# Wider TensorE tiles in three Fourier stages of an FNO tower, with the weight loads and one transpose round moved

**Trace summary.** The page is one execution under the profiler, slowest core; times in us unless marked ns, Lnnn a source line. Parts: engine busy times, 40 slices in busy tenths (PEclk is TensorE's granted clock), DMA queues, the critical chain, the costliest instruction groups (busy, mean ns, idle before and its releaser), DMA issues.

```text
span 1914.8 us, 152102 instructions
## 1 busy us (share of the span) xinstructions
PE 1698.5 (89%) x69122; PEld 1317.9 (69%) x69122; DVE 1082.3 (57%) x1709; ACT 1055.7 (55%) x1932; POOL 491.0 (26%) x661
## 2 busy tenths in 40 slices
PE   5799999997999989979998899799999995777695
PEld 5678878996788789968887899688865452333242
DVE  2556664554566645546665455466640006999658
ACT  1367774443677744436776354377777785333312
POOL 6133345001333430013335200133320001355100
PEclk8899998998999999999999999899999997999798
DMA  5545566665799966658999556399986560000000
GB/s 115 107 168 193 192 232 225 237 238 140 282 356 356 355 226 233 243 145 326 352 354 349 198 222 255 140 332 353 356 319 217 205 225 0 1 0 0 0 1 22
DMA packets 92570, 395.76 MB, mean 207 GB/s; under 512 B 29776, under 2 KB 46288, under 8 KB 46544
## 3 DMA queue, kind: packets, MB, share of 16 engines
q1 hardware_dynamic: 74064, 260.43, 39.7%
q10 hardware_dynamic: 18432, 134.23, 18.1%
HBM read 256.21 MB, written 138.41 MB: 206 GB/s over the span
## 4 chain that ended last, share of the span: by engine, by line
PE 77%; DVE 11%; issue 6%; DMA 2%; ACT 2%; POOL 0%; DVEq 0%; SPq 0%; POOLq 0%; ACTq 0%
PE ps_p L120 33%; PE ps_q L120 29%; PE ps_q L366 5%; DVE z_buf L959 4%; PE ps_q L529 3%; PE ps_p L529 3%; DMA xt_scratch<-px_buf 2%; DVE px_buf L956 2%; PE ps_p L871 1%; PE ps_p L833 1%; ACT px_buf L468 1%; PE ps_q L149 1%; DVE px_buf L1020 1%; DVE yt L377 0%; DVE px_buf L1010 0%
## 5 line engine op out<-in xcount | busy, mean ns | idle before, releaser
L344 POOL COPY t_in<-modes 128x200 f32 (+1 forms) x264 | 134.3, 541 | 988.5 <-PE ps_q L366 506.9
L399 DVE COPY z_buf<-ps_q 128x512 f32<-128x512 f32 x384 | 242.1, 684 | 222.1 <-PE ps_q L120 222.0
L377 DVE COPY yt<-ps_q 64x320 f32<-64x320 f32 x528 | 255.1, 483 | 96.0 <-PE ps_q L366 90.5
L120 PE MATMUL ps_q<-tabs,yt 64*40 64x64 f32 x16384 | 268.7, 222 | 27.2 <-issue 12.2
L468 ACT ACTIVATE px_buf<-ps_p 128x512 f32<-128x512 f32 x512 | 264.5, 603 | 38.2 <-PE ps_p L120 35.5
L120 PE MATMUL ps_p<-tabs,z_buf 40*64 40x64 f32 x16384 | 272.4, 221 | 9.8 <-issue 9.8
L377 ACT COPY yt<-ps_q 64x320 f32<-64x320 f32 x528 | 222.6, 422 | 103.8 <-PE ps_q L366 99.3
L120 PEld LDWEIGHTS ps_q<-tabs,yt 64*40 64x40 f32 x16384 | 252.4, 117 | 34.5 <-issue 34.5
L120 PEld LDWEIGHTS ps_p<-tabs,z_buf 40*64 40x64 f32 x16384 | 254.0, 135 | 19.1 <-issue 10.4
L366 PEld LDWEIGHTS ps_q<-tabs,t_in 64*128 64x128 f32 x2640 | 95.9, 140 | 123.0 <-issue 123.0
L120 PE MATMUL ps_p<-tabs,px_buf 64*64 64x40 f32 (+1 forms) x8448 | 138.3, 229 | 13.4 <-issue 13.4
(11 more groups left out here) (213 smaller groups left out, 2431.9 us busy)
## 6 DMA issues: line engine op xcount, KB each, us to landing
px_buf<-xt_scratch SPq DMA_DIRECT2D x182, 1024.0 KB, 6.0
xt_scratch<-px_buf ACTq DMA_DIRECT2D x128, 1024.0 KB, 4.8
z_buf<-xt_scratch SPq DMA_DIRECT2D x48, 1024.0 KB, 5.8
w_raw<-in_sw SPq DMA_DIRECT2D x16, 400.0 KB, 10.2
px_buf<-in_x SPq DMA_DIRECT2D x4, 768.0 KB, 9.0
xr_scratch<-z_buf SPq DMA_DIRECT2D x2, 768.0 KB, 7.9
xr_scratch<-g_b SPq DMA_DIRECT2D x2, 768.0 KB, 8.9
z_buf<-xr_scratch SPq DMA_DIRECT2D x64, 24.0 KB
```

The lines of the kernel that those rows point to most:

```text
L120: return pe.matmul(*a, skip_group_check=True, **k)
L344: nc.gpsimd.tensor_copy(turned[:, 0, :, :, r], src[:, :, :, r]).then_inc(s["t_in_ready"], 1)
L377: last = copy(dst[:, :, v].rearrange("p o (r x) -> p o r x", r=2), src[:, 16 * e:16 * e + 16, :, 0:KEPT // 2])
L399: return copy(z_px.rearrange("p (w o) -> p w o", o=CH)[:, :, c:c + 8], SLOT[half][e].rearrange("p (w o) -> p w o", o=8))
```

**Timings so far.**

| what | value |
|---|---|
| time, median of 3 runs | 1919.27 us |
| profiled execution: own time / span | 1916.59 us / 1914.8 us |
| mean granted TensorE clock, share of full speed | 0.955 |
| busy share: PE, PEld, DVE, ACT, POOL | 89%, 69%, 57%, 55%, 26% |
| chain that ended last: PE, DVE, issue, DMA | 77%, 11%, 6%, 2% |
| front of layer 0, 160 to 240 us: PE busy, DMA share | 78.99 of 80 us, 0.53 |
| front of layer 1, 500 to 640 us: PE busy, DMA share | 138.07 of 140 us, 0.97 |
| back of layer 1, 700 to 820 us: PE busy, DMA share | 118.01 of 120 us, 0.64 |

**Reference program.**

```python
def _spectral_conv(x, w):                        # M1 = M2 = 20
    x_ft = jnp.fft.rfft2(x, norm='ortho')
    out = jnp.einsum('bixy,ioxy->boxy', x_ft[:, :, :M1, :M2], w.astype(x_ft.dtype))
    out_ft = jnp.zeros((B, w.shape[1], H, W // 2 + 1), dtype=x_ft.dtype)
    out_ft = out_ft.at[:, :, :M1, :M2].set(out)
    return jnp.fft.irfft2(out_ft, s=(H, W), norm='ortho')

x = coords @ fc0_w + fc0_b
x = jnp.transpose(x, (0, 3, 1, 2))
for sw, cw, cb in ((sw0, cw0, cb0), (sw1, cw1, cb1), (sw2, cw2, cb2), (sw3, cw3, cb3)):
    x1 = _spectral_conv(x, sw)
    x2 = jnp.einsum('bchw,oc->bohw', x, cw) + cb[None, :, None, None]
    x = _gelu(x1 + x2)
x = jnp.transpose(x, (0, 2, 3, 1))
x = _gelu(x @ fc1_w + fc1_b)
return (x @ fc2_w + fc2_b)[..., 0]
```

**Change tried.** Inverse w, inverse h and forward w took tiles of 64 rows by 64 columns and now take 64 by 128, so that two matmuls become one; `yt` gets a layout with 64 columns for each image, the last 24 of them zero. The raw forward h goes from 64x32 tiles in four PSUM banks, one a step, to 64x64 tiles in two pairs of banks. The loads of the next layer's raw weights move from the start of the front into the back, behind the loads of its second quad; the load of the tail's table moves behind the first loads of the head. The first transposition round of the back goes ahead of the wait for the front's last gelus.

```diff
-        yt = yt_buf[:, 0:1280]
+        yt = yt_buf[:, :]
...
 def pe_f0_h(pe, m):
-                if u >= 4:
-                    pe.wait_ge(s["f0_h_act"] if u % 2 else s["f0_h_dve"], (u - 4) // 2 + 1)
+                if u >= 2:
+                    pe.wait_ge(s["f0_h_act"] if u % 2 else s["f0_h_dve"], (u - 2) // 2 + 1)
...
-                            for wh in range(2):
-                                r = 64 * b + 32 * wh
-                                dst = P_BANK[u % 4][r:r + 32, 120 * p:120 * p + 120]
+                            to, at = 64 * ((b + p) % 2), 120 * (p // 2)
+                            dst = P_BANK[2 * (u % 2) + p % 2][to:to + 64, at:at + 120]
...
 def modes_out(eng, copy, done, l, i, b):
-                    dst = yt[64 * e:64 * e + 64, 640 * b:640 * b + 640].rearrange("p (o v x) -> p o v x", v=2, x=KEPT)
-                    last = copy(dst[:, :, v].rearrange("p o (r x) -> p o r x", r=2),
+                    dst = yt[64 * e:64 * e + 64, :].rearrange("p (o b n) -> p b o n", b=2, n=64)[:, b]
+                    dst = dst[:, :, KEPT * v:KEPT * v + KEPT]
+                    last = copy(dst.rearrange("p o (r x) -> p o r x", r=2),
                                 src[:, 16 * e:16 * e + 16, :, 0:KEPT // 2])
...
 def pe_inverse_w(pe, l, i):
-                        for b in range(2):
-                            c = 640 * b + 40 * (8 * half + o)
-                            last = mm(pe, SLOT[half][e][64 * b:64 * b + 40, o:o + 505:8], yt[64 * e:64 * e + 64, c:c + 40],
-                                      g_w[(l + 1) % 2][64 * e:64 * e + 64, 0:64], start=True, stop=True)
+                        c = 128 * (8 * half + o)
+                        last = mm(pe, SLOT[half][e][:, o:o + 505:8], yt[64 * e:64 * e + 64, c:c + 128],
+                                  g_w[(l + 1) % 2][64 * e:64 * e + 64, 0:64], start=True, stop=True)
...
 def pe_inverse_h(pe, l, i, phase):
                 for at in range(4):
-                    for to in range(0, 4, 2):
-                        for b in range(2):
-                            bank = half + 2 * ((b + phase) % 2)
-                            w, c = 16 * bank + 4 * at + to, 128 * at + 64 * b
-                            last = mm(pe, P_BANK[bank][32 * to:32 * to + 64, c:c + 64],
-                                      z_px[64 * b:64 * b + 40, 32 * w:32 * w + 64], g_h2[64 * b:64 * b + 40, :],
-                                      start=False, stop=True)
+                    for b in range(2):
+                        bank = half + 2 * ((b + phase) % 2)
+                        w, c = 16 * bank + 4 * at, 128 * at + 64 * b
+                        last = mm(pe, P_BANK[bank][:, c:c + 64], z_px[64 * b:64 * b + 40, 32 * w:32 * w + 128],
+                                  g_h2[64 * b:64 * b + 40, :], start=False, stop=True)
...
 def pe_forward_w(pe, l, q):
-                        for to in (0, 64):
-                            for x in range(2):
-                                a = 128 * (KXI * r + k) + to
-                                last = mm(pe, SLOT[0][x][to:to + 64, 200 * p + 40 * k:200 * p + 40 * k + 40],
-                                          a_w[p][64 * x:64 * x + 64, a:a + 64],
+                        for x in range(2):
+                            a = 128 * (KXI * r + k)
+                            last = mm(pe, SLOT[0][x][:, 200 * p + 40 * k:200 * p + 40 * k + 40],
+                                      a_w[p][64 * x:64 * x + 64, a:a + 128],
...
 def pe_back(pe, l):
             pe.wait_ge(s["s3_act"], TURNS * (l + 1))
+            pe_turn(pe, l, 0, 0)
             pe.wait_ge(s["x_ready"], X0 + 128 * (l + 1))
-            pe_turn(pe, l, 0, 0)
             pe_turn(pe, l, 0, 1)
...
 for l in range(4):                                       # SyncE
                 load_conv(sp, l, 0, 0)
-                if l < LAST:
-                    load_weights(sp, l + 1)
-                else:
-                    load_tail(sp)
                 load_conv(sp, l, 0, 1)
...
                     for p in range(2):
                         load_back(sp, l, 0, p, p)
-                    with sp.Fori(1, QUADS) as q:
+                    for p in range(2):
+                        load_back(sp, l, 1, p, 2 + p)
+                    load_weights(sp, l + 1)
+                    with sp.Fori(2, QUADS) as q:
...
             for p in range(2):
                 load_head(sp, 0, p)
+            load_tail(sp)
```

More of the change, by code:

```diff
@@ L171, in pe_f0_h @@
                         for b in range(2):
-                            for wh in range(2):
-                                r = 64 * b + 32 * wh
-                                dst = P_BANK[u % 4][r:r + 32, 120 * p:120 * p + 120]
[L175 to L178, removed]
+                            to, at = 64 * ((b + p) % 2), 120 * (p // 2)
+                            dst = P_BANK[2 * (u % 2) + p % 2][to:to + 64, at:at + 120]
+                            last = mm(pe, dst.rearrange("p (r k s) -> p r k s", r=2, k=3)[:, :, k],
+                                      src[64 * b:64 * b + 64, k, :],
+                                      f_h2[64 * b:64 * b + 64, :].rearrange("p (r s) -> p r s", r=2),
+                                      start=True, stop=True)
                 last.then_inc(s["pe_f0_h"], 1)
@@ L185, in f0_h_out @@
             c = 480 * (2 * n + par)
-            copy(h_modes[:, c:c + 480], P_BANK[u % 4][:, 0:480]).then_inc(done, 1)
+            dst = h_modes[:, c:c + 480].rearrange("p (a b n) -> p b a n", a=2, b=2)
+            src = (ps_d, ps_e)[par].rearrange("p (b n) -> p b n", b=2)[:, :, 0:240]
+            copy(dst, src.rearrange("p b (a n) -> p b a n", a=2)).then_inc(done, 1)
         def pe_f0_w(pe):
@@ L209, in f0_w_out @@
                 for b in range(2):
-                    src = Q_BANK[2 * b + th][64 * x:64 * x + 60, 0:320].rearrange("p (t m) -> p m t", t=8)
-                    dst = w_modes[64 * x:64 * x + 60, :].rearrange("p (m t b) -> p b m t", b=2, t=16)
-                    copy(dst[:, b, :, 8 * th:8 * th + 8], src).then_inc(done, 1)
+                    src = Q_BANK[2 * b + th][64 * x:64 * x + 60, 0:320].rearrange("p (u t m) -> p m u t", u=4, t=2)
+                    dst = w_modes[64 * x:64 * x + 60, :].rearrange("p (m u c) -> p m u c", u=8, c=4)
+                    dst = dst[:, :, 4 * th:4 * th + 4, 1:3] if b else dst[:, :, 4 * th:4 * th + 4, 0:4:3]
+                    copy(dst, src).then_inc(done, 1)
         def pe_lift(pe):
@@ L550, in pe_forward_w @@
                     for r in range(2):
-                        for to in (0, 64):
-                            for x in range(2):
-                                a = 128 * (KXI * r + k) + to
-                                last = mm(pe, SLOT[0][x][to:to + 64, 200 * p + 40 * k:200 * p + 40 * k + 40],
-                                          a_w[p][64 * x:64 * x + 64, a:a + 64],
-                                          f_w2[64 * x:64 * x + 64, 40 * r:40 * r + 40],
-                                          start=(r == 0), stop=(r == 1))
+                        for x in range(2):
+                            a = 128 * (KXI * r + k)
+                            last = mm(pe, SLOT[0][x][:, 200 * p + 40 * k:200 * p + 40 * k + 40],
+                                      a_w[p][64 * x:64 * x + 64, a:a + 128],
+                                      f_w2[64 * x:64 * x + 64, 40 * r:40 * r + 40],
+                                      start=(r == 0), stop=(r == 1))
             last.then_inc(s["pe_e"], 1)
```

**Forecast.** TensorE was taken to bound front and back. Front +26, forward w +12, early round -5, issue gaps -12 and loads +5 us summed to +26 us; doubting the pace, it placed the time lower, at 1936 us (1864 to 1962).

**After the run.** The kernel now needs 70.8% more time.

The kernel takes 3277.86 us after the change (3266.75 to 3286.5) against 1919.35 us before: 1.7076 times as long, with a 95% interval of 1.7019 to 1.7133. The profiled execution took 3266.75 us and has a span of 3264.9 us.

What follows compares the result with a forecast made beforehand.

Steps and rivals of the forecast that it cites:

- the pace of the wide tile: Inverse w, inverse h, forward w: a 64x128 matmul was taken to cost 32 ns a record, as the existing transpositions do.
- a limit by the number of instructions: Old 64x64 tiles: 14.0 to 14.8 ns a record, 14.5 with 40 columns streamed, so they looked bound by instruction count.
- The front's 26 us: Front: first half of inverse w (+0.13 us) and inverse h (+0.17 us), estimated 0.2 us for 128 pairs, +26 us.
- forward w's 12 us: Back: forward w goes from 2.54 to 2.79 us, 0.25 us more for 48 quads, +12 us.
- the faster case: Wide matmuls bound by columns streamed (27 ns for 64, 18 for 40): 1860 us; chance of faster 0.40.
- The early transposition round: Back: the round ahead of the gelus saves up to 1.84 us in three backs, -5 us.
- the later weight loads: Weights' 10.52 us of queue ahead of the third quad's pixels, and tail's table ahead of head's: +5 us not hidden.
- the raw stage: The changed raw forward h was counted as nothing.
- 12 us less in issue gaps: Where loops begin: half the instructions should shorten the issue gaps, a guess of -12 us.

**Why the prediction was wrong.**

The prediction was 1936 us, 1864 to 1962 us; the kernel took 3277.86 us. Slower, at a chance of 0.52, was right as a direction, but it came from a sum with the wrong pace, and the size was wrong by far.

**The step that failed** is the pace of the wide tile. The prediction said: "But the kernel already has 64x128 tiles, the transpositions: 32 in 1.22 us [...] are 32 ns a record", and "I take that pace for the new matmuls". A plain float32 matmul in the same tile takes 56 to 57 ns a record at 2.4 GHz and 107 to 109 ns at 1.2 GHz. With the kernel's own transpositions done as plain matmuls, same tiles and operands, a record went from 32 to 56 ns and the kernel from 1922.92 to 2182.15 us. A transposition was the wrong stand-in for a matmul.

**The main cause** of the outcome is this pace in the three widened stages, and the fall of TensorE's clock that came with it. With the tiles put back and all other parts of the change kept, the kernel took 1914.4 us (ratio 0.9978 to before, 0.9959 to 0.9997) and the clock was 0.952 again. The pace goes with the columns of weights: at 1.2 GHz a record with 128 columns takes 107 to 109 ns, about a cycle for each column, and with 104 columns loaded in place of 128 inverse w went from 6.96 to 5.69 us. It does not go with the columns streamed past them: at 2.4 GHz forward w with 40 and inverse h with 64 both take 57 ns. Two points stay open. Fewer columns of weights are also fewer rows of output, and the runs don't tell the two apart; and a transposition with 128 columns loaded takes 32 ns, and what spares it is not shown.

A record of the narrow 64x64 tile takes 14.0 to 14.8 ns at the full clock. The wide one halves the number of records and makes each nearly four times as long. What the prediction read from the old tiles, a limit by the number of instructions, is not contradicted: their pace is about the same with 40 and 64 columns streamed, and also with 40 (inverse w) and 64 (inverse h) columns loaded, so neither count sets it there. The error was to go from there to the wide tile by way of a transposition.

The Trainium skill, "TensorE: Matmul & The Clock Gate", section "LDWEIGHTS (loading the stationary operand)", says that a weight load takes P/1.2 ns for P columns and does not depend on the rows. By that, an estimate for 128 columns is 107 ns. The trace has 107 ns a record at 1.2 GHz for inverse h with 40 rows and 109 ns for inverse w with 64, and 56 to 57 ns at 2.4 GHz, so the matmuls bear the rule out and its figure fits the lower clock; the transpositions, at 56 ns at 1.2 GHz, do not follow it.

**The term that was missing** is the clock. The prediction had none for it. In the front of layer 0 the granted clock was 0.50 for 430 us, with TensorE busy for all of them; before, it was 1.00 there (160 to 240 us). A pair took 16.8 us in place of 5.8 us. If a pair took just half at the full clock, 8.4 us, then of the 11.0 us added 2.6 us would be the pace and 8.4 us the clock; inverse h measured at the full clock takes a little more than half (3.67 us against 6.83 us), so the clock's part is somewhat smaller.

For the whole kernel, a mean of 0.671 means that 2148 of 3264.9 us passed at 1.2 GHz (two levels only: 2 x 0.329 of the span), before 172 of 1914.8 us; if TensorE bounded all of it, halving both gives an estimate of about 990 us for the clock, and leaves some 370 us of the 1358 us for the pace. Summed the other way, inverse h alone lasts 1.65 us longer at the full clock (3.75 us for 2.10 us) and forward w 2.10 us (4.64 us for 2.54 us); with 1.65 us for inverse w too, which no run shows at the full clock, 128 pairs and 48 quads make some 520 us of pace and leave some 840 us for the clock. By either estimate the clock cost more than the pace.

What the clock follows is only partly shown. Inverse h widened alone cost 272 us and lowered the clock to 0.75 in the front of layer 0; forward w widened alone cost 182 us, with 0.77 in a part of a back. But the transpositions done as matmuls, as slow a record, left it at 1.00 over most of the backs, with a mean of 0.946 against 0.948 before, and their 259 us are nearly all pace; only near the start of layer 2's back was it low with TensorE always busy (0.53 over 20 us). So the slow pace is not sufficient, and what in the three stages lowers the clock stays open. TensorE's busy share is no guide: it was 100% at 0.50.

**The smaller terms.** The front's 26 us and forward w's 12 us had the right sign and were mis-sized: at the full clock inverse h took 3.67 us and not 2.27 us, and forward w 4.57 us and not 2.79 us. The front's term was also small by its own working: 0.13 and 0.17 us are 0.30 us, or 38 us for 128 pairs, and the prediction put 0.2 us. Its sum of +26 us is 1945 us, and it placed the time at 1936 us. The limits that the faster case named, the evictions of `yt` and a DMA share of 0.97, never came into play: that share fell to 0.18 in the front of layer 0. (That case's 27 ns for 64 columns is 17 ns for 40, and not 18.)

The early transposition round (-5 us), the later weight loads (+5 us) and the raw stage (nothing) cancelled in the prediction; with the tiles put back, the parts that were left came to about -4 us together (0.2%). The round itself handed its wait on: the second round waited 2.26 us for ScalarE, which does the gelus ahead of the first round's eviction, so that in layer 1 from the last inverse h to the first forward h 7.89 us passed in place of 8.51 us, 0.6 us less and not 1.84 us. For half the matmuls the prediction guessed 12 us less in issue gaps. TensorE's idle time that the trace puts down to issue fell from 57.9 to 23.6 us (49.7 us with the tiles put back), but whether the fewer instructions or the slower ones did that, the runs don't tell.

**What to carry to other kernels.**

Before two narrow tiles are joined into a wide one, take the price of a record from a plain matmul of that type and that number of weight columns; a transposition in the same tile is no stand-in, and half the instructions are no gain where each takes nearly four times as long. With little to stream for each load, 64x64 tiles of float32 did the same work here in about half the TensorE time at the full clock (inverse h 2.10 us against 3.75 us). Put the granted clock into the sum whenever a stage of TensorE changes: here, by estimate, it cost more than the pace, and a busy share of 100% said nothing of it.

**What the runs showed of the hardware that was not expected.**

- A float32 matmul in a 64x128 tile costs 56 to 57 ns a record at 2.4 GHz with 40 or 64 columns streamed, a transposition 32 ns and a 64x64 record 14.0 to 14.8 ns, the last with 40 or 64 columns loaded.
- The Trainium skill, "TensorEngine Tiling (Array Packing)", section "Key Properties", says that different tiles can load weights and multiply in parallel. The runs fit it for four 64x64 tiles: their 14.8 ns with 64 columns loaded is below the 27 ns (64 cycles at 2.4 GHz) that one column a cycle, tile after tile, would take. For the two 64x128 tiles the runs show 128 cycles a record at 1.2 GHz; they can't tell two loads of 128 cycles in turn from two of 256 cycles side by side. Both give the times measured.
- The granted clock can stay at 1.2 GHz for 430 us on end with TensorE busy throughout. In the back of layer 1, at a mean of 0.75, it fell and rose within a loop of 13.6 us: 32 transpositions took 1.22 us as at the full clock, and 96 records of forward h behind forward w 2.80 us in place of 1.61 us.

```profile
1409.31 1.22 PE L529 MATMUL ps_q<-tabs,px_buf 64*128 64x64 f32 x32
...
1411.35 5.11 PE L120 MATMUL ps_q<-tabs,h_w 64*128 64x40 f32 x80
1416.38 2.80 PE L120 MATMUL ps_q<-tabs,px_buf 64*64 64x40 f32 x96
```
